# A wait of VectorE for its own last product, ahead of each product and between its two halves

### What does this kernel compute?

```python
e = stack([tbl_f[ids[:, f]] for f in range(39)], axis=1)      # 1024 x 39 x 32
def cin(h0, h, W):                                            # W: (F0 * Fi, 128)
    return einsum('bid,bjd,ijk->bkd', h0, h, W.reshape(F0, Fi, 128))
conv1 = cin(e, e, W1)
hidden1, final1 = conv1[:, :64], conv1[:, 64:]
conv2 = cin(e, hidden1, W2)
z = sum(concatenate([final1, conv2], axis=1), axis=2)         # 1024 x 192
h = concatenate([z, dense_ctx], axis=1)                       # 1024 x 208
h = maximum(h @ W_top1 + b_top1, 0)
h = maximum(h @ W_top2 + b_top2, 0)
y = h @ W_top3
```

### What does the change do?

Ahead of the first half of each product but a quarter's first, VectorE waits until the second half of the product before is complete. Between the two halves of a product it waits until the first half is complete. The semaphores are those that the products already raise; the work itself and its order are as before.

```diff
@@ -893,6 +893,9 @@
                         dve.wait_ge(looked_up, len(jobs))
                     if quarter >= 2:
                         dve.wait_ge(main_done, quarter - 1)
+                else:
+
+                    dve.wait_ge(prod_ready[k - 1], 2 * quarter + 2)
                 rows = ROWS_OF[k]
                 operands = []
                 for of in ARRAYS_OF[k]:
@@ -904,6 +907,9 @@
                         operands.append(xt[0:rows, quarter % 2, :])
                 for g in range(2):
                     lo, hi = g * GT, (g + 1) * GT
+                    if g == 1:
+
+                        dve.wait_ge(prod_ready[k], 2 * quarter + 1)
                     nc.vector.tensor_tensor(prod[0:rows, quarter % 2, k, lo:hi], operands[0][:, lo:hi],
                                             operands[1][:, lo:hi], ALU.mult).then_inc(prod_ready[k], 1)
```

### What did one profiled run look like?

The page is one execution under the profiler, slowest core; times in us unless marked ns, Lnnn a source line. Parts: engine busy times, 40 slices in busy tenths (PEclk is TensorE's granted clock), DMA queues, the critical chain, the costliest instruction groups (busy, mean ns, idle before and its releaser), DMA issues.

```text
span 465.1 us, 12914 instructions
## 1 busy us (share of the span) xinstructions
PE 424.2 (91%) x5266; PEld 313.5 (67%) x5266; DVE 370.8 (80%) x632; ACT 254.1 (55%) x526; POOL 290.9 (63%) x272
## 2 busy tenths in 40 slices
PE   2774879978999999999999899999999799999997
PEld 1454436755877687768677587768776577778787
DVE  3999899979598896889688887898789776879431
ACT  2214037675376737675666637673767457663651
POOL 5778788777877777778777777778787720000000
PEclk9979779999999999999999999999999899999999
DMA  8933765664535653555455553656355444546000
GB/s 248 405 87 88 209 194 156 181 195 135 173 92 177 173 165 109 176 172 175 126 165 166 166 171 112 178 167 180 100 172 167 123 146 124 160 146 181 4 1 0
DMA packets 32634, 70.52 MB, mean 152 GB/s; under 512 B 10888, under 2 KB 16976, under 8 KB 32448
## 3 DMA queue, kind: packets, MB, share of 16 engines
q1 hardware_dynamic: 22864, 64.45, 44.7%
q0 software_dynamic: 8576, 4.41, 5.3%
q10 hardware_dynamic: 1136, 0.86, 0.8%
HBM read 13.44 MB, written 0.00 MB: 29 GB/s over the span
## 4 chain that ended last, share of the span: by engine, by line
POOL 60%; PE 18%; issue 18%; ACT 2%; DMA 1%; DVE 0%; POOLq 0%
POOL x L376 60%; PE acc L439 7%; PE gram L456 4%; PE misc L467 3%; PE fresh L425 1%; PE misc L498 1%; DMA x<-in_tbl,ids 1%; PE misc L477 1%; DMA ids<-in_ids 1%; PE misc L488 0%; ACT tok L617 0%; PE misc L490 0%; ACT g_sum L662 0%; PE gram L477 0%; ACT x_apart L629 0%
## 5 line engine op out<-in xcount | busy, mean ns | idle before, releaser
L376 POOL DMA_INDIRECT x<-in_tbl,ids x268 | 290.7, 1085 | 84.5 <-issue 81.4
L439 PE MATMUL acc<-prod,w_pair 117*32 117x256 f32 (+1 forms) x3584 | 205.8, 387 | 9.3 <-DVE prod L907 5.9
L439 PEld LDWEIGHTS acc<-prod,w_pair 117*32 117x32 f32 (+1 forms) x3584 | 114.7, 112 | 91.8 <-issue 18.2
L907 DVE TENSOR_TENSOR prod<-arrays 117x512 f32<-117x512 f32 x192 | 123.7, 683 | 21.9 <-DMA arrays<-xt 21.9
L907 DVE TENSOR_TENSOR prod<-xt,arrays 117x512 f32<-117x512 f32 x192 | 124.5, 687 | 8.1 <-DMA arrays<-xt 7.9
L456 PE MATMUL gram<-x_apart,tok 128*103 128x156 f32 x512 | 74.3, 298 | 0.1
L456 PEld LDWEIGHTS gram<-x_apart,tok 128*103 128x103 f32 x512 | 68.0, 169 | 3.4 <-issue 3.1
L657 ACT ACTIVATE m_sum<-gram 64x640 f32<-64x640 f32 (+1 forms) x62 | 42.4, 684 | 44.5 <-PE gram L456 39.4
L662 ACT ACTIVATE g_sum<-gram 32x384 f32<-32x384 f32 (+2 forms) x155 | 63.3, 409 | 1.8
L629 ACT ACTIVATE x_apart<-tok 32x312 f32<-32x312 f32 x128 | 60.1, 469 | 3.5 <-DVE x_apart L933 1.6
L640 ACT ACTIVATE xt<-fresh 117x512 f32<-117x512 f32 x64 | 35.0, 595 | 45.5 <-PE fresh L425 45.5
(11 more groups left out here) (74 smaller groups left out, 211.0 us busy)
## 6 DMA issues: line engine op xcount, KB each, us to landing
arrays<-xt SPq DMA_DIRECT2D x288, 156.0 KB
left<-xt SPq DMA_DIRECT2D x64, 156.0 KB
x<-in_tbl,ids POOLq DMA_INDIRECT x268, 2.4
prod<-in_head_tables SPq DMA_DIRECT2D x4, 512.0 KB, 7.5
w_layer<-in_w_layer SPq DMA_DIRECT2D x1, 1280.0 KB, 14.3
prod<-in_head_ids SPq DMA_DIRECT2D x2, 512.0 KB, 9.2
prod<-in_head_ids SPq DMA_DIRECT2D x2, 384.0 KB, 6.7
kept_ids<-in_kept_ids ACTq DMA_DIRECT2D x6, 128.0 KB
```

Source lines behind the costliest of these rows:

```text
L376: pool.indirect_dma_start(out=x[:, part % RING, i, :], out_offset=None, in_=ap[f"tbl_{f}"], in_offset=bass.IndirectOffsetOnAxis(ap=ids[:, ...
L439: last = nc.tensor.matmul(acc[s * D:(s + 1) * D, half * ACC:(half + 1) * ACC], w_pair[0:rows, k, half * HH:(half + 1) * HH], by_s[:, s, :, :],
L907: nc.vector.tensor_tensor(prod[0:rows, quarter % 2, k, lo:hi], operands[0][:, lo:hi], operands[1][:, lo:hi], ALU.mult).then_inc(prod_ready ...
```

### How long did it take before?

| | before |
|---|---|
| median time, us | 462.37 |
| profiled execution: time, us | 466.88 |
| profiled execution: span, us | 465.1 |
| TensorE (PE) busy | 424.2 us, 91% |
| VectorE (DVE) busy | 370.8 us, 80% |
| ScalarE (ACT) busy | 254.1 us, 55% |
| GpSimd (POOL) busy | 290.9 us, 63% |
| chain that ended last | POOL 60%, PE 18%, issue 18%, ACT 2%, DMA 1% |

### Did it help?

Run time went up by 2.2%.

The changed kernel takes 475.19 us (median of 4 runs, 473.97 to 475.69), against 463.01 us for the kernel before (4 runs, 461.92 to 467.51): a ratio of 1.0219, 95% interval 1.0175 to 1.0263. It is slower by 12 us by the medians and by 10 us (8 to 12) by the ratio, where 458 us was forecast. The ratios here leave out executions over 1.5% above the fastest of their kernel, which matters for the kernel before: its 38 executions beside the experiments took 459.94 to 482.08 us.

What follows compares the result with a forecast made beforehand. The prediction took GpSimd's gathers as what a faster kernel could win on: 7 us won on their path, less 1.5 at the start and about 1 for VectorE falling behind, gives -4.5 us, 458 us, range 449 to 471.

Steps and rivals of the forecast that it cites:

- What bounds the kernel: Main stretch: GpSimd's 268 gathers are what a faster kernel could win on, about 2 us per stretch of 50 us.
- The lock between products and gathers: VectorE products reading two SBUF operands lock out a gather, passed on only at some boundaries; stretching 38 us over 268 gathers.
- The price of a drain: VectorE's wait at each of 448 products costs some 0.11 us, 49 us in all, mostly into VectorE's idle time.
- the balance of the gathers' path: Gathers get in at every boundary, 0.71 us apart: 31 us of stretching in place of 38, so 7 us won.
- The steady part of it: Some 175 gathers among products each wait 0.175 us more for a boundary, 31 us of stretching.
- The cost at the start: At the start, where TensorE waits for the first products, some 1.5 us of drains lie on the path.
- VectorE's own load: VectorE falling behind in short quarters costs about 1 us.
- The strongest other side in the prediction: Gathers win nothing; VectorE, filled to 49 of 50 us, holds TensorE up 1 us per tile: 472 us; slower given 0.33.

### Why was the prediction wrong?

The main cause of the loss (12 us by the medians, 8.5 by the two traces) is that in the main stretch each gather of GpSimd waits for a gap between VectorE's products, and the pauses moved these gaps from 0.62 to 0.725 us apart. A free gather repeats every 1.245 us. Two half products took 1.245 us before, so gaps and gathers met without loss. With the pauses two halves take 1.45 us, the gather takes 1.15 us in place of 0.94, and 134 of the 268 gathers are held up so, 27.6 us in sum for 1.9 before. GpSimd hardly waits for anything else, so all of it arrives at the end: the chain that ended last is 61% gathers in the changed kernel and 60% in the kernel before. Over the six kernels that do all gathers, one trace each:

| kernel | mean gather, ns | stretching, us | last gather ends, us | less stretching | span, us | span less end of last gather |
|---|---|---|---|---|---|---|
| before | 1085 | 38.9 | 375.7 | 336.8 | 465.1 | 89.4 |
| both pauses | 1118 | 47.7 | 384.9 | 337.2 | 473.6 | 88.7 |
| pause between halves alone | 1068 | 34.3 | 371.2 | 336.9 | 462.6 | 91.4 |
| two idle waits at each gather, no pauses | 1092 | 40.7 | 378.5 | 337.8 | 467.6 | 89.1 |
| both pauses, first 6 quarters alone | 1096 | 41.8 | 378.7 | 336.9 | 465.9 | 87.2 |
| both pauses, the other 26 quarters alone | 1142 | 54.1 | 391.0 | 336.9 | 478.1 | 87.1 |

Stretching is (mean - 0.94) x 268, so it differs from the sum over single gathers by 0.1 us. The last gather ends at 337 us plus the stretching in every row, and the kernel ends 87 to 91 us after it. The changed kernel's last gather is 9.2 us later and its span 8.5 us longer. In the row with 91.4 nobody waited for a gather any more; there the gathers had ceased to be the limit.

Point by point:

- What bounds the kernel. The prediction named the gathers, and that held: with 96 of the 222 of tiles 2 to 7 left out the kernel took 0.9879 of its time (0.9826 to 0.9932), and TensorE's groups of layer-2 products came every 49.2 us, where before they were up to 53.0 apart.
- The lock between products and gathers, read from one gather of 3.98 us that went on only where one product gave way to the next. It held: with both pauses, with one and with none, the gathers ran at the pace of the products, 1.45, 1.33 and 1.245 us.
- The price of a drain (a wait of VectorE for its own last instruction), put at 0.11 us. Once the gathers are over, two halves start 1.20 us after the last two in the kernel before and 1.45 with both pauses: 0.125 us per half. This term was nearly right. The prediction counted 14 drains per quarter and the change has 13, as a quarter's first product has no wait ahead of it.
- The step that failed is the balance of the gathers' path: 31 us of stretching for 38, "7 us won". Measured are 47.8 us for 38.8, 9 us lost, so this one term is off by 16 of the 17 us that the forecast missed. The steady part of it was near: 175 gathers of 0.175 us more were forecast, 31 us, and 134 of 0.21 us were measured, 27.6 us. The term had two faults. It set the long stalls to zero, since a gather would get in at every gap; but 11 gathers were still stretched by over 0.7 us, 11.5 us in sum, 10 of them at places where the change puts no pause. And it left out the smaller stretchings beside the steady one, 8.7 us. What the sum had beyond this, 1.5 us at the start and 1 for VectorE falling behind, is small against it.
- The cost at the start, put at 1.5 us. This stays open. With pauses in the first six quarters alone the kernel took 469.55 us, and with pauses in the other 26 alone 474.79 us, beside 19 executions of the kernel before of 459.94 to 482.08 us, median 468.98. So the late pauses cost 5.2 us more, but the early ones may cost anything from nothing to some 7 us. The traces say that the early pauses did not lengthen the path of the gathers: up to 118 us the stretching is 14.5 us with both pauses and 16.8 before, and behind it 33.3 and 22.0.
- VectorE's own load. The prediction took 1 us for it. With the 96 gathers left out the pauses still cost 10.1 us by the medians (456.87 to 467.0). By one trace of each, 6.3 us of it lie before the first layer-2 group and 2.7 from there to the seventh; the 6.3 is not firm, as that group's start varies by 6.7 us among kernels without early pauses. So VectorE is a second limit that the pauses made worse. Taking these gathers out of the changed kernel wins back some 8 us (475.19 to 467.0) and not all of the 12. In the full kernel the gathers' path ends later still and covers this limit.
- The strongest other side in the prediction had the right sign and the time, 472 us for 475.2, by another road: it had the gathers win nothing and VectorE hold TensorE up. It did not think of the gathers losing, and with 96 gathers left out VectorE's pauses cost 2.7 us over six tiles and not 1 us per tile.

What a late field costs is more than the wait. After the changed kernel's VectorE had waited 3.04 us for a gather, TensorE waited 3.94 us and came back at the low clock (busy us of PE, PEld, DVE, ACT, POOL, then the granted clock):

```profile
372.77 0.96 DVE L876 STREAM_TRANSPOSE tok<-x 128x416 f32<-128x416 f32 x1 [3.04 <-DMA x<-in_tbl,ids]
375.68 1.39 PE L425 MATMUL fresh<-const,tok 128*117 128x128 f32 x8 [3.94 <-ACT tok L617]
...
372.00:376.00 4.00, 0.33 (x3) 0.35 (x4) 3.20 (x5) 1.72 (x2) 3.09 (x4) 1.00 0.49 120
376.00:380.00 4.00, 4.00 (x24) 4.00 (x23) 3.93 (x8) 1.19 (x2) 3.09 (x4) 0.57 0.21 50
```

A granted clock of 0.57 in a stretch of 4 us says that most of it ran at 1.2 GHz, not 2.4. The layer-2 group behind this wait took 6.02 us, and 4.63 us in a tile where no wait went before it.

The Trainium skill, "SBUF — State Buffer", the section on SBUF's two separate sides, says that VectorE and GpSimd share a port pair by an exclusive lock, and that a VectorE operation with two SBUF inputs takes part in it against a GpSimd operation that reads SBUF. The traces agree as to who is held up: in the changed kernel between 11 and 40 us, where VectorE is nearly always busy with operations that read at most one operand from SBUF, none of 23 gathers is longer than 0.95 us; of the 224 gathers that run beside a product 174 are longer than 0.97. Products are not all that can hold a gather up: one that starts at 40.14 us and takes 3.88 goes through a MEMSET of 40.59 to 42.73 us.

Left open: 3 to 4 us of the 12. The traces show 8.5, since the profiled execution of before was 4 us over its median. That the scatter of the kernel before (459.9 to 482.1 us over all its executions) comes from how many long stalls fall into an execution fits the table but was not tested. Nor was it tested why a gather misses some gaps and not others: in the changed kernel the missed ones among products are gaps without a pause, but in the kernel before no gap has one and most gathers lost nothing. And no run slowed the gathers alone by a known amount: two idle waits ahead of each gather moved the last one by 2.8 us and the span by 2.5, no more than the kernel's scatter.

### What carries over to other kernels?

When one engine's instructions can start only in the gaps of another's, compare the two periods, not only the length of a stall: a pause that makes each gap easier to catch also moves the next one away, and a waiter whose own period was an exact multiple of the gaps' loses more than the stalls gave back. Count the stalls by size first; here 210 of 268 gathers lost nothing, and the change taxed those. And try the halves of such a change apart: the pause between the halves alone left the time where it was (ratio 0.9973, 0.9932 to 1.0014) and shortened the gathers, the two together cost 2.2%.

### What did the runs show of the hardware?

- A held gather goes on 0.56 to 0.57 us after the start of a half product of 512 columns, not at the end of its record of 0.68 to 0.69 us. At 318.76 us, 3.98 us long, it had 0.94 left at 321.80, and the half before had started at 321.24. With both pauses: the gather of 262.65, 1.15 us long, had 0.94 left at 262.86, 0.57 after the product of 262.29 began.
- Where products and gathers run side by side, GpSimd and VectorE can fall into step by themselves, as between 256 and 260 us of the kernel before. Without gathers two half products of the kernel before take 1.20 us; with gathers they take 1.245, exactly the gather's own period.
- A wait of VectorE for its own last instruction, met as soon as that is complete, cost 0.125 us per half product of 512 columns: 1.45 for 1.20 us per pair with two such waits, 1.33 with one (between the halves).
